# A graph kernel's projection, one matmul of 104 columns or two of 40 in the two column halves

## Chip, cores and metric

One core of a Trainium2 chip. The metric is the device time of one execution in microseconds (us), from the first to the last instruction of the program with what lies around it; lower is better. Three executions of the kernel before took 7150.02, 7162.17 and 7170.09 us (median 7162.17).

## What is computed

Two residual blocks of graph layers on 12500 nodes of 64 features with 200000 edges sorted by target: four layers in all. Cut to what matters:

```python
def spline_conv(x, src, dst, pseudo, W, root, bias, n):      # layers 0 and 1, nine matrices W[k]
    B = basis(pseudo)                                        # (edges, 9)
    msg = sum(B[:, k:k+1] * (x[src] @ W[k]) for k in range(9))
    return segment_sum(msg, dst, n) + x @ root + bias

def rgcn(x, edge_index, edge_type, W, root, bias):           # layers 2 and 3, eight matrices W[r]
    h = einsum('nd,rdf->rnf', x, W)
    return segment_sum(h[edge_type, src], dst, n) + x @ root + bias

h = relu(layernorm(x));  x = x + relu(spline2(relu(spline1(h))))
h = relu(layernorm(x));  x = x + rgcn2(relu(rgcn1(h)))
```

## The kernel before, in words

The kernel turns the order round: it first sums the source rows of each target node separately for each of the 9 (or 8) matrices and multiplies by the matrices afterwards. Edges come in tiles of 128, four tiles make a group (392 groups a layer), and a group's targets lie in a window of 40 nodes (`WINDOW = 40`). For a group, TensorE multiplies each tile's gathered rows (128 edges x 64 features, the stationary operand) by a table `T` (128 edges x 9 matrices x 40 nodes = 360 columns) which VectorE builds. `multiply` (line 801) puts even tiles into partitions 0 to 63 of the PSUM tile `A[par]` and odd tiles into partitions 64 to 127: the two column halves of the array. In layers 2 and 3 the first 8 groups are done that way too ("plain"), the other 384 are "routed": their rows come from rows made earlier by `feed` (line 867), which L1003 (full width) and L1007 (halves) multiply, and a few from a gather on GpSimd (L461), which L1022 multiplies.

ScalarE copies `A` into `A_sb` (L539). Two consecutive groups, `par` 0 and 1, form a pair: in `A_sb` (128 partitions x 9 x 104) the even group's 40 columns stand at 0 to 39 and the odd group's at 64 to 103; the 24 columns between stay zero. Then once per pair, in the program of the next even group:

- `project` (L803 to 811): `Z` (104 x 64 in the PSUM bank `ZY`, columns 384 to 447) = sum over k of `A_sb[:, k, :]` transposed (128 x 104) times `W_sb[l][:, k, :]` (128 x 64, the matrix twice, one below the other, which adds the halves of even and odd tiles), 9 or 8 matmuls in float32.
- ScalarE copies `Z` to `Z_sb` (L545); `spread` (L819) multiplies it by placing matrices `R` (40 x 128, from the two row halves of the array) into `F`, and VectorE adds `F` to the layer's output (`flush`, L1265).

The order on TensorE is written out by hand. In layers 0 and 1 (`trip_of`) an even group is: two `multiply`, `project` of the pair before, two `multiply`, `spread`; an odd one only its four `multiply`. Layer 0 also routes the groups for later: `count_in_block` and `fill` (L831 to L855) with VectorE steps L1270 to L1293 in between, which themselves wait for one another. In the routed part (`main_trip`) an even group is: L1003 x4, L1007 x4, `project`, `feed` half 0, L1022 x4, `spread`, `feed` half 1. The feeding goes on for 280 of 384 groups (`FEED_TRIPS`), which are 140 pairs; the last 104 groups, 52 pairs, have none.

VectorE waits before it builds `T` of a group (`build`, L1240 to L1251; L1451 and L1455 in the routed part) until TensorE has finished `A` two groups earlier, since `T` has two buffers. GpSimd gathers rows by an indirect DMA per tile (L450, 8 per pair in layers 0 and 1; L461, 4 per pair in the routed part) into a ring of six (eight) groups.

Of the kernel before, what the change touches and what calls it, by code (L numbers as in the profile page):

```python
# [13 lines left out]
NODES, EDGES, D = 12500, 200000, 64  # L14
# [4 lines left out]
WINDOW = 40  # L19
# [10 lines left out]
LAYER_K = [SPLINE_K, SPLINE_K, RELATIONS, RELATIONS]  # L30
# [42 lines left out]
def gnn_kernel(nc, x, src, dst, attr, etype, weights, roots, biases, out):  # L73
    ctx = ExitStack()
    with ctx:
        def sb(name, shape, dt=FP32):
            return ctx.enter_context(nc.sbuf_tensor(name, shape, dt))
# [35 lines left out]
        W_sb = [wide3[:, l * SPLINE_K * D:(l + 1) * SPLINE_K * D].rearrange("p (k f) -> p k f", f=D) for l in range(2)]  # L113
# [20 lines left out]
        A_sb = sb("A_sb", [P, SPLINE_K, PAIR])  # L134
# [68 lines left out]
        Z = ZY[0:PAIR, 2 * PARTSW:2 * PARTSW + D]  # L203
# [556 lines left out]
        def _(eng):  # L760
# [43 lines left out]
            def project(l, n, cell=None):  # L804
                eng.wait_ge(s_A_sb, n + (LEAD + 2))
                if cell is not None:
                    eng.wait_ge(s_Y_sb[1], cell + ((l - 2) * CELLS + 1))
                for k in range(LAYER_K[l]):
                    last = eng.matmul(Z, A_sb[:, k, :], W_sb[l][:, k, :],  # L809
                                      start=(k == 0), stop=(k == LAYER_K[l] - 1))  # L810
                last.then_inc(s_Z, 1)

            def spread(k, n, at):
# [71 lines left out]
            for l in range(LAYERS):  # L885
# [30 lines left out]
                def trip_of(n, k, w, tile0, route, first, m):  # L916
                    for place in range(RING):
                        par = place % 2
                        eng.wait_ge(s_A_sb, n + (place + LEAD - 1))
                        eng.wait_ge(s_T, n + (place + 1))  # L920
                        eng.wait_ge(s_rows[place][0], w * 32 + 32)
                        multiply(l, par, GROUP, 0, rows[:, place, 0, :])
                        multiply(l, par, GROUP, 1, rows[:, place, 1, :])
                        if not par:
                            project(l, n + (place - 2))
                        eng.wait_ge(s_rows[place][1], w * 32 + 32)
                        multiply(l, par, GROUP, 2, rows[:, place, 2, :])
                        multiply(l, par, GROUP, 3, rows[:, place, 3, :]).then_inc(s_A, 1)
                        if not par:
                            spread(k + (place // 2 - 1), n + (place - 2), (place // 2 - 1) % 3)  # L930
                        if route:
                            ring = place % QRING
                            count_in_block(m + place, ring, par, True, not (first and place == 0))
                            if not (first and place == 0):
                                fill(m + place, ring, par, tile0 + (place - 3) * GROUP, True, not (first and place < 3))
                    eng.reg_add(groups, groups, RING)
                    eng.reg_add(pairs, pairs, RING // 2)
                    eng.reg_add(trips, trips, 1)

                with eng.Fori(0, sweep_count(eng)):  # L940
# [11 lines left out]
                    if l == 0:  # L952
                        n = eng.snap(groups, min_val=DUMMY + 2, max_val=LAST_N)
                        k = eng.snap(pairs, min_val=1, max_val=LAST_N)
# [3 lines left out]
                        k = eng.snap(pairs, min_val=1, max_val=LAST_N)  # L958
# [6 lines left out]
                        with eng.Fori(0, TRIPS - 2) as trip:  # L965
                            n = eng.snap(groups, min_val=DUMMY + 2, max_val=LAST_N)
                            k = eng.snap(pairs, min_val=1, max_val=LAST_N)
# [6 lines left out]
                    else:  # L974
                        with eng.Fori(0, TRIPS if l < 2 else plain_trips(eng)):
                            n = eng.snap(groups, min_val=DUMMY + 2, max_val=LAST_N)
                            k = eng.snap(pairs, min_val=1, max_val=LAST_N)
                            w = eng.snap(trips, min_val=0, max_val=LAST_N)
                            trip_of(n, k, w, None, False, False, None)
                    n = eng.snap(groups, min_val=DUMMY + 2, max_val=LAST_N)  # L980
                    k = eng.snap(pairs, min_val=1, max_val=LAST_N)
                    project(l, n - 2)
                    spread(k - 1, n - 2, 2)
                    if l == 0:
# [6 lines left out]
                if l >= 2:  # L991
                    r = l - 2

                    def main_trip(n, k, g0, feeds, first):
                        for place in range(UNROLL):
# [16 lines left out]
                            if not par and not (first and place == 0):  # L1012
                                project(l, n + (place - 2), g0 + (EARLY + place) if feeds else CELLS)
# [19 lines left out]
                    k = eng.snap(pairs, min_val=1, max_val=LAST_N)  # L1033
                    main_trip(n, k, 0, True, True)
                    for feeds, t0, t1 in ((True, 1, FEED_TRIPS), (False, FEED_TRIPS, MAIN_TRIPS)):
                        with eng.Fori(0, t1 - t0) as trip:
                            n = eng.snap(groups, min_val=DUMMY + 2, max_val=LAST_N)
                            k = eng.snap(pairs, min_val=1, max_val=LAST_N)
# [3 lines left out]
                    k = eng.snap(pairs, min_val=1, max_val=LAST_N)  # L1042
# [4 lines left out]
        def _(eng):  # L1047
            steps = [0]

            def step(ins):  # L1050
                steps[0] += 1
                ins.then_inc(s_v, 1)

            def settled():
                eng.wait_ge(s_v, steps[0])
# [28 lines left out]
                                          op0=MUL, op1=ADD))  # L1084
            step(eng.memset(all_one[:, :], 1.0))
            step(eng.memset(slots_raw[:, :, :], 0.0))
            step(eng.memset(block_i[:, 0:DUMMY], BLOCKS))
            settled()
            step(eng.memset(A_sb[:, :, :], 0.0))
# [428 lines left out]
```

## Time and profile before

| | |
|---|---|
| median of three executions | 7162.17 us |
| profiled execution, whole | 7154.26 us |
| its span, first to last instruction | 7152.5 us |
| PE busy / weight loads | 6243.8 us (87%) / 3790.7 us (53%) |
| VectorE / ScalarE / GpSimd busy | 4668.2 / 3298.3 / 4482.5 us |
| granted TensorE clock, mean | 0.790 |
| `project`, matmul records | 7056 (layers 0, 1), 6272 (layers 2, 3) |

The profile has a page of the whole execution and views of its trace: busy time by stretch (with the TensorE clock that was granted), who waited for whom, the chain of work that ended last, and the instructions in order of time. Times in rows are us from the span's start. In the timeline a row is a run of instructions of one line, with the start of the first, the time that they cover, and in brackets the idle time of the engine before it; matmuls overlap, so from one row's start to the next row's start is the time that a run really holds the engine. In the chain of work the durations are cut where the next piece takes over.

### The profile page before, as it was taken

The numbers are of one execution on the slowest core, as the hardware profiler recorded it, in microseconds if no ns is written. First come the engines' busy times: TensorE is split into PE (matmuls) and PEld (weight loads), VectorE is DVE, ScalarE is ACT, GpSimd is POOL, SyncE is SP. The second block draws the span as 40 slices with busy tenths as digits, with TensorE's granted clock in tenths as the row PEclk, the third lists the DMA queues.
The fourth block names the chain that finished last, engine by engine and source line by source line (L and its number), as shares of the span: only waits on it lengthen the run. The fifth ranks groups of instructions, "written<-read, shape, count | busy, mean of one in ns | idle before, by whom it ended". The sixth has DMA issues, their size and how long they took to land.

```text
span 7152.5 us, 165621 instructions
## 1 busy us (share of the span) xinstructions
PE 6243.8 (87%) x44686; PEld 3790.7 (53%) x44686; DVE 4668.2 (65%) x8820; ACT 3298.3 (46%) x9852; POOL 4482.5 (63%) x4738
## 2 busy tenths in 40 slices
PE   5888888888888888888888856999999859999998
PEld 3555555555555444444444433666665535666655
DVE  6777776776776444444444453888888827888887
ACT  4555555555553222222222235666663355666643
POOL 5766676776675777777777750555556514555565
PEclk8777777777777666666666655999999959999999
DMA  3111111111112111111111134555553254555533
GB/s 105 26 24 24 24 24 24 25 24 24 24 24 57 26 26 26 26 26 26 26 26 26 26 104 134 143 142 142 142 141 75 76 158 125 141 142 142 142 86 81
DMA packets 451058, 502.48 MB, mean 70 GB/s; under 512 B 119416, under 2 KB 370296, under 8 KB 450488
## 3 DMA queue, kind: packets, MB, share of 16 engines
q0 software_dynamic: 150912, 154.84, 12.9%
q1 hardware_dynamic: 212280, 231.30, 11.5%
q10 hardware_dynamic: 87808, 115.66, 4.9%
q8 instruction: 26, 0.43, 0.0%
q14 instruction: 32, 0.26, 0.0%
HBM read 366.17 MB, written 139.11 MB: 71 GB/s over the span
## 4 chain that ended last, share of the span: by engine, by line
PE 57%; POOL 19%; issue 12%; DVE 5%; DVEq 3%; ACT 2%; ACTq 1%; DMA 0%; POOLq 0%; SPq 0%; PEldq 0%
POOL rows L450 19%; PE ZY L809 16%; PE A L801 10%; PE A L1022 7%; PE A L1003 6%; PE F L819 5%; PE A L1007 4%; PE ZY L867 2%; PE G L867 2%; DVEq L1261 2%; PE C L831 2%; PE C L833 2%; ACT wide L584 1%; PE G L848 1%; ACTq L590 1%
## 5 line engine op out<-in xcount | busy, mean ns | idle before, releaser
L450 POOL DMA_INDIRECT rows<-table,index x3168 | 2990.9, 944 | 1118.5 <-issue 946.8
L461 POOL DMA_INDIRECT rows_p<-table,index_p x1536 | 1448.6, 943 | 1347.7 <-ACT index_p L735 1072.0
L801 PE MATMUL A<-T,rows 128*64 128x360 f32 (+1 forms) x6336 | 1800.3, 679 | 318.1 <-DMA rows<-table,index 284.0
L1451 DVE TENSOR_TENSOR T<-C,slots_raw 98x1280 bf16<-98x1280 f32 x768 | 1145.7, 1492 | 354.9 <-PE A L1022 352.4
L1251 DVE TENSOR_TENSOR T<-N,coef 128x1440 f32<-128x1440 f32 (+1 forms) x784 | 1296.1, 1653 | 82.3 <-DVE coef L1244 0.5
L539 ACT ACTIVATE A_sb<-A 128x360 f32<-128x360 f32 (+1 forms) x1568 | 707.2, 451 | 1343.5 <-PE A L801 1126.6
L1240 DVE TENSOR_TENSOR N<-N,rel 128x160 f32<-128x160 f32 (+1 forms) x784 | 260.4, 332 | 1402.5 <-PE A L801 1395.4
L809 PEld LDWEIGHTS ZY<-wide,A_sb 128*104 128x104 f32 x7056 | 986.9, 236 | 340.8 <-issue 273.2
L809 PE MATMUL ZY<-wide,A_sb 128*104 128x64 f32 x7056 | 1051.4, 326 | 0.8 <-ACT A_sb L539 0.6
L545 ACT ACTIVATE Z_sb<-ZY 104x64 f32<-104x64 f32 x784 | 175.7, 224 | 1582.9 <-PE ZY L809 1582.9
L801 PEld LDWEIGHTS A<-T,rows 128*64 128x64 f32 x6336 | 457.2, 179 | 834.7 <-issue 399.1
L819 PEld LDWEIGHTS F<-Z_sb,R 40*128 40x128 f32 x6272 | 497.5, 222 | 527.4 <-issue 526.4
L809 PEld LDWEIGHTS ZY<-W,A_sb 128*104 128x104 f32 x6272 | 607.7, 172 | 105.5 <-issue 63.9
L809 PE MATMUL ZY<-W,A_sb 128*104 128x64 f32 x6272 | 661.6, 259 | 2.2 <-ACT A_sb L539 2.2
L1455 DVE TENSOR_TENSOR T<-C,spill_raw 128x640 f32<-128x640 f32 x768 | 625.9, 815 | 0.0
L819 PE MATMUL F<-Z_sb,R 40*128 40x64 f32 x6272 | 616.2, 324 | 3.3 <-ACT Z_sb L545 2.5
L1265 DVE TENSOR_TENSOR H<-F,H 128x128 f32 x1576 | 452.3, 287 | 208.9 <-DVE H L1265 173.1
L1003 PE MATMUL A<-T,wide 98*128 98x320 bf16 x3072 | 546.8, 300 | 41.6 <-issue 24.6
L1022 PE MATMUL A<-T,rows_p 128*64 128x320 f32 x3072 | 578.8, 455 | 0.0
L562 ACT ACTIVATE rows_p<-rows_p,spill_at 128x128 f32<-128x128 f32 x1536 | 487.2, 389 | 83.9 <-DVE spill_at L1293 83.9
L555 ACT ACTIVATE R<-R_square,one 104x256 f32<-104x256 f32 x784 | 393.5, 502 | 166.1 <-ACT wide L584 166.1
L584 ACT ACTIVATE wide<-G 96x384 bf16<-96x384 f32 x784 | 376.5, 480 | 185.0 <-PE G L867 175.0
(166 smaller groups left out, 6303.7 us busy)
## 6 DMA issues: line engine op xcount, KB each, us to landing
y<-wide ACTq DMA_DIRECT2D x784, 144.0 KB
wide<-y SPq DMA_DIRECT2D x768, 147.0 KB
wide<-loc SPq DMA_DIRECT2D x784, 96.0 KB
rows<-table,index POOLq DMA_INDIRECT x3168, 2.4
rows_p<-table,index_p POOLq DMA_INDIRECT x1536
table<-H SPq DMA_DIRECT2D x16, 640.0 KB, 3.9
H<-x SPq DMA_DIRECT2D x2, 3136.0 KB, 11.2
table<-x SPq DMA_DIRECT2D x4, 960.0 KB, 10.1
```

What stands on the lines that cost most here:

```text
L450: eng.indirect_dma_start(rows[:, place, t, :], None, table[l], bass.IndirectOffsetOnAxis(ap=index[:, place, t:t + 1], axis=0),).then_inc(s ...
L461: eng.indirect_dma_start(rows_p[:, place, t, :], None, table[l], bass.IndirectOffsetOnAxis(ap=index_p[:, place, t:t + 1], axis=0),).then_i ...
L539: eng.activation(at[0:height, :, :], A[par][0:height, 0:ks * WINDOW].rearrange("p (k n) -> p k n", n=WINDOW), ACT.Copy)\
L562: eng.activation(O_square[:, t, :], ordinal_c[:, :], ACT.Square, bias=spill_at[:, par, t:t + 1], scale=-1.0).then_inc(s_O_square, 1)
L801: return eng.matmul(A[par][half * D:(half + 1) * D, 0:LAYER_K[l] * WINDOW], rows_t, T[:, par, t, 0:LAYER_K[l] * WINDOW], start=(t < 2), st ...
L809: last = eng.matmul(Z, A_sb[:, k, :], W_sb[l][:, k, :], start=(k == 0), stop=(k == LAYER_K[l] - 1))
L819: last = eng.matmul(F[par][:, i * D:(i + 1) * D], R[par * D:par * D + WINDOW, at, i * P:(i + 1) * P], Z_sb[par * D:par * D + WINDOW, :], s ...
L1003: eng.matmul(at[:, 0:REL_W], rows_y[0:BLOCKS, p, s * PARTSW:s * PARTSW + 2 * D], TB[0:BLOCKS, par, s, :], start=(s == 0), stop=False, skip ...
L1022: last = eng.matmul(at[u * D:(u + 1) * D, 0:REL_W], rows_p[:, place, u, :], TP[:, par, u, :], start=False, stop=True, skip_group_check=True)
L1251: eng.tensor_tensor(made, S[par][:, 0:tiles, :].unsqueeze(2).to_broadcast([P, tiles, ks, WINDOW]), coef[:, par, 0:tiles, :].unsqueeze(3).t ...
L1451: eng.tensor_tensor(TB[0:BLOCKS, par, :, :], line[0:BLOCKS, :].unsqueeze(1).to_broadcast([BLOCKS, SLOTS, REL_W]), slot_keys[0:BLOCKS, bass ...
L1455: eng.tensor_tensor(TP[:, par, :, :], line.unsqueeze(1).to_broadcast([P, SPILL, REL_W]), spill_keys[:, bass.ds(at, 1), :].rearrange("p a s ...
```

## The change

`project` issues, for each k, two matmuls instead of one: 40 columns of the even group into rows 0 to 39 of `Z`, then 40 columns of the odd group into rows 64 to 103, both with the same moving operand. The zero columns between are no longer multiplied, so rows 40 to 63 of `Z`, which ScalarE still copies, are cleared once at the start.

```diff
                 for k in range(LAYER_K[l]):
-                    last = eng.matmul(Z, A_sb[:, k, :], W_sb[l][:, k, :],
-                                      start=(k == 0), stop=(k == LAYER_K[l] - 1))
+                    for par in range(2):
+                        last = eng.matmul(Z[par * D:par * D + WINDOW, :], A_sb[:, k, par * D:par * D + WINDOW],
+                                          W_sb[l][:, k, :], start=(k == 0), stop=(k == LAYER_K[l] - 1))
                 last.then_inc(s_Z, 1)
...
             step(eng.memset(slots_raw[:, :, :], 0.0))
+            step(eng.memset(Z, 0.0))
             step(eng.memset(block_i[:, 0:DUMMY], BLOCKS))
```

## Rows read from the trace of the kernel before

**Rows 1.** Page, part 2: TensorE busy and its granted clock, 40 slices.
```profile
PE   5888888888888888888888856999999859999998
...
PEclk8777777777777666666666655999999959999999
```
**Rows 2.** Busy by stretch: layer 0, layer 1, layer 2 routed with feeding and without.
```profile
core 0: us, PE busy (x) PEld busy (x) DVE busy (x) ACT busy (x) POOL busy (x), PEclk, DMA share, GB/s
200.00:2000.00 1800.00, 1594.54 (x11955) 1007.60 (x11956) 1264.22 (x3326) 1041.13 (x3485) 1259.91 (x1337) 0.74 0.14 24
2400.00:4100.00 1700.00, 1444.27 (x7144) 788.81 (x7144) 793.55 (x1363) 372.00 (x1193) 1285.00 (x1362) 0.63 0.15 26
4500.00:5360.00 860.00, 860.00 (x7403) 528.79 (x7402) 704.83 (x1058) 531.44 (x1454) 498.38 (x529) 1.00 0.56 142
5370.00:5660.00 290.00, 273.51 (x2358) 169.01 (x2356) 238.79 (x294) 103.02 (x342) 182.94 (x194) 1.00 0.31 73
```
**Rows 3.** Waits, layer 1 (2400 to 4100): us in total, times, longest.
```profile
POOL rows L450 <- issue: 415.1, 1362, 0.3
```
**Rows 4.** Busy by stretch, two neighbouring pairs of layer 0 (columns of rows 2).
```profile
1005.20:1017.50 12.30, 12.30 (x73) 7.71 (x73) 7.38 (x21) 5.83 (x21) 7.73 (x9) 0.52 0.12 22
1017.50:1027.20 9.70, 7.05 (x74) 4.58 (x72) 7.57 (x21) 6.73 (x22) 7.36 (x8) 1.00 0.17 27
```
**Rows 5.** Chain of work in layer 0 (start us, us, what).
```profile
1005.18 3.31 PE ZY L809 x18
1008.49 1.40 PE A L801 x4
1009.89 1.05 PE F L819 x8
...
1012.37 2.60 PE A L801 x8
...
1017.52 1.79 PE ZY L809 x18
```
**Rows 6.** Timeline of PE, layer 2 routed, without feeding.
```profile
5501.65 0.46 PE L1007 MATMUL A<-T,wide 98*64 98x320 bf16 x4
5501.95 0.71 PE L1022 MATMUL A<-T,rows_p 128*64 128x320 f32 x4
5502.97 0.70 PE L1003 MATMUL A<-T,wide 98*128 98x320 bf16 x4 [0.32 <-issue]
5503.60 0.46 PE L1007 MATMUL A<-T,wide 98*64 98x320 bf16 x4
5503.99 1.68 PE L809 MATMUL ZY<-W,A_sb 128*104 128x64 f32 x16
5505.60 0.76 PE L1022 MATMUL A<-T,rows_p 128*64 128x320 f32 x4
```
**Rows 7.** Timeline of PE, layer 3 routed, with feeding.
```profile
6500.47 0.46 PE L1007 MATMUL A<-T,wide 98*64 98x320 bf16 x4
6500.86 1.68 PE L809 MATMUL ZY<-W,A_sb 128*104 128x64 f32 x16
6502.37 0.33 PE L867 MATMUL G<-wide 128*96 x2
...
6506.97 0.33 PE L1007 MATMUL A<-T,wide 98*64 98x320 bf16 x2
```
**Rows 8.** Timeline of PE, layer 0: the smallest matmuls.
```profile
1500.74 0.17 PE L838 MATMUL C<-over,before 128*128 128x4 f16 x1
1500.77 0.17 PE L839 MATMUL C<-over,all_one 128*128 128x2 f16 x1
1500.80 0.16 PE L840 MATMUL C<-over,all_one 128*128 128x1 f16 x1
```
**Rows 9.** Waits, layer 2 routed with feeding (4500 to 5360).
```profile
DVE T L1451 <- PE A L1022: 128.2, 133, 1.0
```
**Rows 10.** Timeline of DVE, layer 2 routed, without feeding: two successive waits.
```profile
5500.64 1.49 DVE L1451 TENSOR_TENSOR T<-C,slots_raw 98x1280 bf16<-98x1280 f32 x1 [0.79 <-PE A L1022]
...
5506.57 1.49 DVE L1451 TENSOR_TENSOR T<-C,slots_raw 98x1280 bf16<-98x1280 f32 x1 [0.85 <-PE A L1022]
```

## The prediction, made before the changed kernel was run

> **What bounds the kernel now.** I read the page's slices first, then busy time by stretch, then the waits and the timeline of each stage. TensorE looks like the bound everywhere (8 or 9 tenths of nearly every slice), but its clock shows three regimes [rows 1]; each stage has its own price for a saved microsecond of TensorE.
>
> Layers 2 and 3, routed part. PE is busy in all of 860 us at the full granted clock, 2.4 GHz [rows 2]. A pair of groups takes 6.50 us while feeding is on (start to start of the same L1007, [rows 7]). VectorE has one real wait per pair, for PE: 128.2/133 = 0.96 us [rows 9]. So PE is the bound and VectorE needs 6.50 - 0.96 = 5.54 us. Without feeding a pair takes 5.93 us (5500.64 to 5506.57, [rows 10]), and PE has a hole of 0.32 us ahead of L1003 in each [rows 6]. That hole does not free the projection: VectorE waits for the even group's `A` (0.79 and 0.85 us, [rows 10]), then builds `T`, then PE does L1003, L1007, `project`, L1022 and so releases VectorE again. The projection lies inside this loop, and what it loses the loop loses, down to VectorE's 5.93 - 0.85 = 5.08 us.
>
> Layer 1. GpSimd issued 1362 gathers in 1700 us, one in 1.248 us, and each of them had only its issue gap before it (1362 times, 415.1 us in all, never over 0.3) [rows 2, 3]. GpSimd is full: 8 gathers of a pair take 9.98 us. PE is busy 85% at a mean clock of 0.63 and waits for it.
>
> Layer 0. 1337 gathers in 1800 us, one in 1.346 us [rows 2], so some 10.75 us a pair against the same floor of 9.98. Pairs alternate: one at half clock (0.52, 1.2 GHz nearly throughout) in which PE is busy all of its 12.3 us, then one at 2.4 GHz of 9.7 us with PE busy for 7.05 [rows 4]. PE sets the first; in the second it waits for VectorE's routing steps and for rows.
>
> By the same 2 cycles a column, a projection record has 64 x 2 / 1.2 = 107 ns of streaming and 104 x 2 / 1.2 = 173 ns of weight load. 18 of them hold PE for 3.31 us at half clock [rows 5]: 18 x 0.173 = 3.12 plus 0.19. At full clock they hold it for 1.79 us, and 16 for 1.61 us (5503.99 to 5505.60, [rows 6]) or 1.51 us when L867, of full width as well, follows [rows 7]. The difference of 0.10, less the rounding, is the change of shape: 0.09 us at 2.4 GHz. So 16 steps hold 1.51 us, with some 0.05 us for the start 0.0915 us each (0.087 by the cycles, 0.005 over). The projection is bound by weight loads, of which 24 columns in 104 are zeros, and its 64 columns of streaming are hidden.
>
> The price of a change of shape stands also in L1007, four records in halves: 0.30 us when L1022, halves too, follows and 0.39 when the full-width projection does [rows 6]. At half clock I take 0.14 us: 0.20 less the 0.05 of a run's start.
>
> The Trainium skill says that changing the tiling mode drains TensorE ("TensorEngine Tiling (Array Packing)", Key Properties); the 0.30 against 0.39 us agrees. It also says, under "TensorE: Matmul & The Clock Gate", Part 3, that a weight load overlaps matmuls in flight only when the row group differs. The two new halves share all rows, so by that rule loads would be bare. The trace speaks against it: the old projection has one row group, and its 107 ns of streaming already vanish behind 173 ns of load. What that rule would give stands as a rival below.
>
> **What it costs after.** Each k has two float32 matmuls, 4 records instead of 2, in pairs that lie in different halves. A step of two records streams 64 columns in both halves at once (107 ns at half clock, 53 at full) and loads 40 columns in each (67 and 33 ns). The trace shows that halves stream at once (L801), that a load of 64 columns behind a step of L801 adds nothing (the 0.60 us above), and that loads of two row halves run at once: L819's eight records of 128-column weights take 1.05 us [rows 5] = 4 x 0.213 + 0.20, where eight loads in turn would be 1.7. It does not show whether loads of two column halves run at once. Bounds of a step: 107 ns if they do, 133 if they don't (58 and 72 ns at full clock, with the 5 ns over). I take the lower, since L801's streams prove two separate ways from the same 128 partitions into the halves. Issue hardly binds: the smallest matmuls start 30 ns apart [rows 8], two in 60 ns, against a step of 107, or 58 at full clock, which at worst becomes 60.
>
> L801, L1007 and L1022 use the same halves, so ahead of the projection no change of shape is left, nor behind it where L801 or L1022 follows. Where L867 follows, one comes back behind it.
>
> - Half clock, 18 records: before 3.31 + 0.14 ahead = 3.45; after 18 x 0.107 + 0.05 = 1.98. Saved 1.47 us.
> - Full clock, 18: before 1.79 + 0.09 = 1.88; after 18 x 0.058 + 0.05 = 1.09. Saved 0.79.
> - Full clock, 16, L1022 follows: 1.61 + 0.09 = 1.70; after 0.98. Saved 0.72.
> - Full clock, 16, L867 follows: 1.51 + 0.09 = 1.60; after 0.98 + 0.09 = 1.07. Saved 0.53.
>
> **The sum by stage.** Layers 2 and 3: 140 pairs with feeding go from 6.50 to 5.97 us, above VectorE's 5.54 and GpSimd's 4 x 1.248 = 4.99; 140 x 0.53 = 74. 52 pairs without go from 5.93 to 5.21, above VectorE's 5.08; 52 x 0.72 = 37. Two layers: 2 x 111 = 223 us. What is late next there is VectorE, with 0.1 to 0.4 us a pair in hand.
>
> Layer 0: 195 pairs. Two neighbours take 12.3 + 9.7 = 22.0 us here, 21.5 by the mean of the gathers. Taking 1.47 off the one and 0.79 off the other gives 19.2, below the two pairs of gathers, 19.95. So GpSimd becomes the bound, the gain is capped at 10.75 - 9.98 = 0.77 us a pair (150 us), and since the clock's swing lets neither engine be full all the time I take 0.65: 127 us.
>
> Layer 1: nothing, GpSimd hides all of it. The cover holds, since PE only gets shorter. Layers 2 and 3 have four projections each around their plain groups, at either clock: 8 x (0.79 to 1.47), say 8 us. The memset costs nothing I can tell: one among ten in the setup, under 0.5 us even if nothing covers it.
>
> Sum: 223 + 127 + 8 = 358 us. The profiled execution took 7154.3, 8 us below the median; 7162 - 358 = 6804.
>
> **Rivals.**
> - Loads of the column halves take turns (step 133 or 72 ns). Saved at full clock: 0.31 with L867 behind, 0.50 without, 2 x (140 x 0.31 + 52 x 0.50) = 139 us; layer 0: 1.0 and 0.54 off two neighbours, just the floor, some 100 us. 7162 - 240 = 6922. For it: no row excludes it. Against: L819's loads from two row halves overlap.
> - The clock takes layer 0's gain. With less to do, PE is idle sooner and is granted 2.4 GHz less often; layer 1, with PE busy 85%, has 0.63 against 0.74 [rows 2]. At half clock throughout, a pair of layer 0 would take 12.3 - 1.47 = 10.8 us, no less than now. Then only 223 + 8 are left: 6931. Against it: at half clock PE would be busy all the time, and such stretches are followed by full clock now [rows 4].
> - Slower: for short streams the halves take turns, or bare loads cost as much (the skill's row-group rule gives a step of 67 + 107 = 174 ns at half clock, as long as now, if the halves at least load and stream together; if not even that, it is this case or worse). Then a step of two records is 2 x 107 = 213 ns against 173, and 117 against 92. Full clock: 16 x 0.117 + 0.05 = 1.92, +0.41 a pair with L867 behind, +0.22 without, 2 x (57 + 11) = 138 us; layer 0 +0.44 on the half-clock pairs and +0.2 on part of the others, some 55; layer 1 about 10, as PE passes GpSimd's pace at half clock. 7162 + 203 = 7365. It decides from a step of 0.173 (0.092) upward. Against it: L801, L1007 and L1022 show no such turn-taking at 320 and 360 columns.
> - No effect beyond noise: the two effects cancel, as the row-group rule's 174 ns would make them but for the saved changes of shape. 7150.
>
> **Chances.** Forecast 0.68; loads in turns 0.12; clock 0.10; slower 0.08; no effect 0.02. The range: below, GpSimd's floor in layer 0 (150) and steps without the 5 ns (2 x 192 x 16 x 0.005 = 31 more) give 412, 6750; above it takes in both partial rivals, 6940. It leaves out 0.10. A measurement of this kernel can tell about 0.3% (21 us) from no change; faster by more than that 0.90, within 0.02, slower 0.08.
>
> **What would show it.** Right: 36 records per projection in layers 0 and 1 that hold PE for about 1.1 us at full clock and 2.0 at half; L809 x32 for 1.0 us; L1007 ahead of the projection 0.30 instead of 0.39; pairs of 5.97 and 5.2 us; VectorE's wait for L1022 down from 0.96 to about 0.4; in layer 0 one gather in 1.25 to 1.28 us; layer 1 unchanged to a few us. Wrong: L809's steps at 72 or 117 ns; layer 0's gathers still 1.34 us apart with a lower clock; new waits of PE for `T` in the routed part; a granted clock below 1.00 there.

## The result, and the profile after

The changed kernel took 6725.93 us (median of four executions, 6725.54 to 6727.86) against 7156.86 for the kernel before (7150.02 to 7170.09): a ratio of 0.9398, 95% interval 0.9383 to 0.9413, or 431 us less. I had forecast 358 us less; the time lies 24 us below the range. Direction and mechanism held, the size did not: too little was forecast, in layer 0 above all. 5 of those 24 us are the median of the kernel before, which is 7156.86 us here and was 7162.17 in the forecast.

The page's slices of the changed kernel, against [rows 1]:

```profile
PE   5777878787776766667666664899999958999998
...
PEclk9888888878887677777777765799999958999999
```

TensorE is less busy in most of the first 24 slices, and its granted clock there is mostly higher, not lower. By stretch, in the columns of [rows 2]: layer 0, layer 1, layer 2 with feeding and without.

```profile
200.00:2000.00 1800.00, 1424.08 (x16257) 874.66 (x16259) 1378.08 (x3611) 1134.35 (x3787) 1360.60 (x1443) 0.83 0.15 26
2400.00:3900.00 1500.00, 1038.04 (x9014) 546.45 (x9012) 701.66 (x1203) 327.99 (x1053) 1134.01 (x1202) 0.71 0.15 26
4330.00:5100.00 770.00, 770.00 (x9362) 458.83 (x9360) 692.41 (x1041) 511.64 (x1430) 490.28 (x521) 1.00 0.64 156
5120.00:5360.00 240.00, 226.01 (x3044) 137.43 (x3040) 230.05 (x286) 99.64 (x332) 179.74 (x191) 1.00 0.36 86
```

In layer 0 GpSimd now issues 1443 gathers in 1800 us, one in 1.247, the pace that only layer 1 had before (one in 1.248, [rows 2]). With feeding PE is still busy all the time. Without it VectorE is busy for 230 of 240 us: it has become the bound there. With feeding VectorE's wait for PE ahead of `T` has shrunk from 0.96 us ([rows 9]) to 48.5/126 = 0.38, as expected.

Where the time went, measured from the first to the last `spread` of each layer (196 of them) in both traces:

| | before, us | after, us | less | forecast |
|---|---|---|---|---|
| layer 0 | 2090.0 | 1925.4 | 164.6 | 127 |
| layer 1 | 1928.4 | 1929.6 | -1.2 | 0 |
| layer 2 | 1241.8 | 1111.2 | 130.6 | 111 |
| layer 3 | 1241.4 | 1113.3 | 128.1 | 111 |
| between and around the layers | 650.9 | 644.4 | 6.5 | 8, with the plain groups |

The projection in PE's timeline, without feeding (against [rows 6]) and with feeding (against [rows 7]):

```profile
5204.17 0.70 PE L1004 MATMUL A<-T,wide 98*128 98x320 bf16 x4 [0.27 <-issue]
5204.81 0.46 PE L1008 MATMUL A<-T,wide 98*64 98x320 bf16 x4
5205.10 1.06 PE L810 MATMUL ZY<-W,A_sb 128*40 128x64 f32 x32
5206.00 0.71 PE L1023 MATMUL A<-T,rows_p 128*64 128x320 f32 x4
```
```profile
6200.01 0.46 PE L1008 MATMUL A<-T,wide 98*64 98x320 bf16 x4
6200.30 1.06 PE L810 MATMUL ZY<-W,A_sb 128*40 128x64 f32 x32
6201.30 0.37 PE L868 MATMUL G<-wide 128*96 x2
...
6205.93 0.46 PE L1008 MATMUL A<-T,wide 98*64 98x320 bf16 x4
```

Lines behind `project` have moved by one or two (L1007 is L1008, L1022 is L1023, L1451 is L1453). Start to start of the next line, 32 records hold PE for 0.90 us (5205.10 to 5206.00) where 16 held it for 1.61, and 1.00 where L868 follows (before 1.51). L1008 ahead of it takes 0.29 instead of 0.39 us: no change of shape. The pair with feeding takes 6205.93 - 6200.01 = 5.92 us, before 6.50.

At half clock, in layer 0, the same run holds PE for 1080.17 - 1078.26 = 1.91 us (3.31 before, [rows 5]):

```profile
1078.26 2.16 PE L810 MATMUL ZY<-wide,A_sb 128*40 128x64 f32 x36
1080.17 1.44 PE L801 MATMUL A<-T,rows 128*64 128x360 f32 x4
```

The one instruction more in the setup, the clearing of `Z`, takes VectorE 0.11 us.

### The profile page after: what moved, and what is told of

It reads as the page before. It is cut to its first block, busy times and chain, and to the rows that moved or that the text cites. A ratio compares the mean times of both kernels' runs of the same rounds, so it can differ in the third digit from the quotient of the medians.

```text
span 6723.9 us, 192278 instructions
## 1 busy us (share of the span) xinstructions
PE 5360.0 (80%) x58014; PEld 3170.6 (47%) x58014; DVE 4667.0 (69%) x8821; ACT 3278.4 (49%) x9852; POOL 4483.9 (67%) x4738
## 4 chain that ended last, share of the span: by engine, by line
POOL 40%; PE 28%; issue 20%; DVE 5%; DVEq 2%; ACT 2%; ACTq 1%; POOLq 1%; DMA 0%; PEldq 0%; SPq 0%
POOL rows L450 40%; PE A L1023 6%; PE A L1004 5%; PE ZY L810 4%; PE A L1008 3%; PE G L868 3%; PE F L820 3%; PE ZY L868 3%; DVEq L1263 2%; ACT wide L584 2%; DVE T L1457 1%; ACTq L590 1%; PE A L801 1%; DVE H L1267 1%; PE F L781 1%
## 5 line engine op out<-in xcount | busy, mean ns | idle before, releaser
L450 POOL DMA_INDIRECT rows<-table,index x3168 | 2992.0, 944 | 972.9 <-issue 961.4
L801 PE MATMUL A<-T,rows 128*64 128x360 f32 (+1 forms) x6336 | 1690.5, 620 | 830.8 <-DMA rows<-table,index 802.8
L1453 DVE TENSOR_TENSOR T<-C,slots_raw 98x1280 bf16<-98x1280 f32 x768 | 1145.6, 1492 | 110.0 <-PE A L1023 108.1
L801 PEld LDWEIGHTS A<-T,rows 128*64 128x64 f32 x6336 | 410.1, 167 | 1319.0 <-DMA rows<-table,index 849.4
L810 PEld LDWEIGHTS ZY<-wide,A_sb 128*40 128x40 f32 x14112 | 730.9, 169 | 241.5 <-issue 228.1
L810 PE MATMUL ZY<-wide,A_sb 128*40 128x64 f32 x14112 | 733.7, 286 | 0.6 <-ACT A_sb L539 0.6
L820 PEld LDWEIGHTS F<-Z_sb,R 40*128 40x128 f32 x6272 | 445.3, 200 | 503.5 <-issue 502.5
L1023 PE MATMUL A<-T,rows_p 128*64 128x320 f32 x3072 | 573.8, 452 | 0.0
L820 PE MATMUL F<-Z_sb,R 40*128 40x64 f32 x6272 | 553.5, 298 | 3.8 <-ACT Z_sb L545 2.5
L868 PE MATMUL G<-wide 128*96 (+1 forms) x1568 | 328.6, 297 | 159.7 <-ACT wide L584 84.7
L584 ACT ACTIVATE wide<-ZY 96x384 bf16<-96x384 f32 x784 | 376.8, 481 | 122.5 <-PE ZY L868 121.6
```

What stands on the lines that cost most here:

```text
L450: eng.indirect_dma_start(rows[:, place, t, :], None, table[l], bass.IndirectOffsetOnAxis(ap=index[:, place, t:t + 1], axis=0),).then_inc(s ...
L584: eng.activation(y_sb[0:SPAN, p, half * 2 * PARTSW:(half + 1) * 2 * PARTSW], Y[half][0:SPAN, 0:2 * PARTSW], ACT.Copy).then_inc(s_Y_sb[half ...
L801: return eng.matmul(A[par][half * D:(half + 1) * D, 0:LAYER_K[l] * WINDOW], rows_t, T[:, par, t, 0:LAYER_K[l] * WINDOW], start=(t < 2), st ...
L810: last = eng.matmul(Z[par * D:par * D + WINDOW, :], A_sb[:, k, par * D:par * D + WINDOW], W_sb[l][:, k, :], start=(k == 0), stop=(k == LAY ...
L820: last = eng.matmul(F[par][:, i * D:(i + 1) * D], R[par * D:par * D + WINDOW, at, i * P:(i + 1) * P], Z_sb[par * D:par * D + WINDOW, :], s ...
L868: last = eng.matmul(Y[half][0:SPAN, i * PARTSW:(i + 1) * PARTSW], pick[:, p, slot * SPAN:(slot + 1) * SPAN], parts[:, bass.ds(b, 1), :].re ...
```

## The experiments

The theory after the result: the projection was bound by weight loads. In two halves, loads and streams of both halves run at once, so that it is bound by 64 columns of streaming, and it no longer changes the array's shape; this comes through wherever PE is in the critical loop and stops at GpSimd's gathers in layers 0 and 1. The main rivals: the gain is only the shorter load; loads take turns; layer 0 is bound by something else. Runs 7 and 9 are medians of four executions, all others a single one; the four of the changed kernel lay within 2.3 us. Times of layers are taken from the first to the last `spread`, as above.

**1. The halves apart in the order.**

```diff
-                for k in range(LAYER_K[l]):
-                    for par in range(2):
+                for par in range(2):
+                    for k in range(LAYER_K[l]):
```

> The same 18 (16) small matmuls, but all k of the even group first, then all k of the odd group, so that neighbours in the order lie in the same column half. Theory A (the halves overlap only because matmuls for different halves stand next to each other in the order): each record streams alone, 107 ns at half clock and 56 at full; a projection holds PE for 32 x 0.056 = 1.79 us in the routed part instead of 0.90, pairs there go from 5.92 to about 6.7 us with feeding, the whole to 6726 + 2 x (140 x 0.8 + 52 x 0.9) = about 7040, plus some of layer 0 (3.85 us a projection at half clock), 7100. Rival B (the hardware reorders across the halves by itself, or the gain came from shorter weight loads alone): 0.90 to 1.0 us and 6726.

7201.11 us, slower than the kernel before (7160.4 us beside it). The projection holds PE for 1.69 us, with feeding, and a pair takes 6.63 us:

```profile
5105.41 1.76 PE L810 MATMUL ZY<-W,A_sb 128*40 128x64 f32 x32
5107.10 0.37 PE L868 MATMUL G<-wide 128*96 x2
```

Theory A holds in its mechanism. Each record starts 56 ns after the one before it; in the changed kernel two start within 4 ns of each other, and the next two 52 to 56 ns later. The hardware did not bring the halves together over a distance of eight matmuls (16 records). It does look a few records ahead. Around the turn from one half to the other, the records start 0.67, 0.68, 0.73, 0.76, 0.78, 0.82 and 0.84 us after the first: two rows side by side, 55 to 56 ns apart but for one gap of 86. Taken by this spacing, the first record of the odd half starts ahead of the last three of the even half. Behind the projection it is the same without feeding: the first record of L1023, which goes to the even half, starts ahead of the projection's last three.

```profile
5510.06 0.48 PE L1023 MATMUL A<-T,rows_p 128*64 128x320 f32 x1
5510.11 0.33 PE L810 MATMUL ZY<-W,A_sb 128*40 128x64 f32 x3
```

My slower rival assumed such turn-taking at a higher price, 1.92 us; whether the change gains or loses depends on this order alone. The whole was expected at 7040 to 7100 us and is 100 us above that. The miss lies in layer 0: 2126 us, 201 more than in the changed kernel and 36 more than before the change, where I had put "some". Layers 2 and 3 take 1247 us each, 6 more than before the change (with feeding a pair is longer, without it is 5.73 us and shorter than before). Why layer 0 loses so much was not followed up.

**2. 64 columns in each half.**

```diff
-PAIR = D + WINDOW
+PAIR = 2 * D
...
-                        last = eng.matmul(Z[par * D:par * D + WINDOW, :], A_sb[:, k, par * D:par * D + WINDOW],
+                        last = eng.matmul(Z[par * D:par * D + D, :], A_sb[:, k, par * D:par * D + D],
```

> Both matmuls load 64 columns instead of 40 (A_sb and Z are 128 wide, the 24 columns more are zeros); streaming is unchanged. Theory A (weight loads of the two column halves run at once, and a step is bound by the longer of load and stream): load 53 ns, stream 53 ns at full clock, so nothing changes: 0.90 us in the routed part, 6726. Rival B (the loads take turns and only hid so far): two loads are 107 ns, a projection in the routed part 1.7 us, whole about 7030.

6744.11 us, 18 more than changed. The projection holds PE for 1.03 us (5004.46 to 5005.49) instead of 1.00:

```profile
5004.46 1.10 PE L810 MATMUL ZY<-W,A_sb 128*64 128x64 f32 x32
5005.49 0.37 PE L868 MATMUL G<-wide 128*96 x2
```

Loads in turn would have given 1.7 us. So loads of the two column halves run at once, which no row of before showed, and A holds but for 2 ns a step. A step with load and stream of equal length (53 ns each) costs 58 ns; with the 40-column load it costs 56. The Trainium skill's rule that a load overlaps matmuls in flight only in another row group ("TensorE: Matmul & The Clock Gate", Part 3) is contradicted here: both halves use all rows. The same Part of the Trainium skill also lets a load go ahead when it targets the background weight buffer; no run here shows which buffer a load takes.

**3. One matmul of 66 columns at full width.** Of the odd group's 40 columns 38 are left out.

```diff
-                    last = eng.matmul(Z, A_sb[:, k, :], W_sb[l][:, k, :],
+                    last = eng.matmul(Z[0:D + 2, :], A_sb[:, k, 0:D + 2], W_sb[l][:, k, :],
```

> The kernel before with one matmul of 66 columns per k, which still takes the full width of the array; the odd group's other 38 columns are left out. It takes the weight loads down and leaves the changes of shape. Load 66 x 2 / 2.4 = 55 ns. Theory A (the changed kernel saves by two things, shorter loads and no change of shape): the projection steps at about 60 ns and holds PE 16 x 0.060 + 0.05 = 1.0 us where L867 follows, with 0.23 from L1007 to it instead of 0.13; pairs with feeding 6.50 - 0.52 = 5.99 us, without 5.40 (0.3 more than changed), whole about 6726 + 2 x (140 x 0.06 + 52 x 0.25) = 6770. Rival B (the change of shape is free and the step of 56 ns comes from the halves alone): a step of 92 ns as before, 7157, or equal to the changed kernel, 6726.

6841.31 us:

```profile
5054.58 0.46 PE L1007 MATMUL A<-T,wide 98*64 98x320 bf16 x4
5054.98 1.17 PE L809 MATMUL ZY<-W,A_sb 128*66 128x64 f32 x16
5055.98 0.33 PE L867 MATMUL G<-wide 128*96 x2
```

The projection holds PE for 1.00 us, and L1007 ahead of it for 0.40 against 0.29 in the changed kernel. (The expectation's 0.23 and 0.13 us for this are misread; the difference is as it says.) Pairs take 6.00 and 5.38 us; both were expected (5.99 and 5.40). Run 2 had loads of nearly the same length, 64 columns, and steps of 58 ns against 60 here, but L1008 ahead of its projection took 0.30 us. So the 0.10 us belongs to the change from halves to full width and not to the length of the load.

Of the 431 us, 316 come with the shorter weight load at full width; the halves bring the other 115. Most of these are the changes of shape and the starts behind them: run 2, with nearly the same step, is 97 us below this one. By stage the 115 are 33 and 31 us in layers 2 and 3 and 51 in layer 0 (1976.6 us against 1925.4). Layer 0, where I had expected nothing, makes 51 of the 71 us by which the whole missed 6770; the other 20 are in layers 2 and 3. This run leaves out 38 of the columns that the kernel needs. A full-width matmul with all 80 columns side by side was not tried. By its load (80 x 2 / 2.4 = 67 ns, plus 5) it would hold PE for about 1.2 us, an estimate, so against a kernel with the right result the halves are worth more than these 115 us.

**4. The change in layers 2 and 3 alone.**

```diff
-                    for par in range(2):
-                        last = eng.matmul(Z[par * D:par * D + WINDOW, :], A_sb[:, k, par * D:par * D + WINDOW],
+                    for lo, hi in (((0, PAIR),) if l < 2 else ((0, WINDOW), (D, PAIR))):
+                        last = eng.matmul(Z[lo:hi, :], A_sb[:, k, lo:hi],
```

> The change in layers 2 and 3 alone. Theory A (gains add up by stage, layer 0 gave 165 us, layer 1 nothing): 6726 + 165 = 6891; layer 0 again at 10.72 us a pair and a granted clock of 0.74. Rival B (part of layer 0's or 1's behaviour comes from elsewhere in the program): anything 20 us off.

6892.8 us. The stages add up; layer 0 is back at 2086.2 us and a granted clock of 0.74, layer 1 at 0.63.

**5 and 6. Half of the gathers in layers 0 and 1**, in the changed kernel and in the one before. The sums are then of other rows.

```diff
-                            for t in range(GROUP):
+                            for t in (0, 2):
...
-                        eng.wait_ge(s_rows[place][0], w * 32 + 32)
+                        eng.wait_ge(s_rows[place][0], w * 16 + 16)
...
-                        multiply(l, par, GROUP, 1, rows[:, place, 1, :])
+                        multiply(l, par, GROUP, 1, rows[:, place, 0, :])
...
```

> The changed kernel with half of the gathers in the groups of layers 0 and 1 (tiles 0 and 2 of each group; tiles 1 and 3 reuse their rows, so the sums are of other rows). GpSimd's floor of 9.98 us a pair falls to 5.0. Theory A (after the change GpSimd is the bound of layers 0 and 1): both get faster, layer 1 to what PE needs, some 8.3 us a pair at half clock or less, layer 0 to 9 us or less; layers 2 and 3 unchanged. Rival B (after the change layer 0 is bound by the routing steps on VectorE or by PE at half clock): layer 0 stays near 9.9 us a pair and only layer 1 moves.

> The kernel before with the same half of the gathers. Theory A (GpSimd hid the change's gain in layer 1 and capped it in layer 0): here PE is the bound of both layers, at some 9.8 us or less in layer 1 and 10.5 or less in layer 0, and against the run above layer 1 differs by 0.9 to 1.5 us a pair, 170 to 300 us, where with all gathers it differed by nothing. Rival B (layer 1's time is not GpSimd's): layer 1 stays at 9.98 us a pair.

| | layer 0 | layer 1 |
|---|---|---|
| before, all gathers | 2090.0 | 1928.4 |
| before, half | 2087.1 | 1138.8 |
| after, all | 1925.4 | 1929.6 |
| after, half | 1900.9 | 965.6 |

(us from first to last `spread`; whole kernels 6366.07 and 5737.29 us.) Layer 1 shrinks by 790 us in the kernel before and by 964 in the changed one: GpSimd's gathers set its time in both. The change is now worth at least 173 us there, 0.89 us a pair, just under the 0.9 to 1.5 expected. It is a lower bound, because in the changed kernel GpSimd is full again: 561 gathers in 700 us (first row below), one in 1.248, which is 4.99 us a pair, and the pair takes 4.96. That 0.89 is also about what PE saves on a projection at full clock (which both had there) does not show that PE sets the pace. Theory A is shown for layer 1 as far as GpSimd hid a gain; how large that gain is without GpSimd stays open.

Layer 0 decides against half of my argument. Before the change GpSimd was no bound at all there (3 us; 10.70 us a pair, where I had expected 10.5 or less), and after it GpSimd costs 24 us: without it layer 0 is at 9.75 us a pair. The waits point at VectorE's routing steps as what sets that, but no run took them away. Changed kernel with half of the gathers, layer 1 and layer 0 by stretch, and the wait that was largest among those of PE in layer 0 (us, times, longest):

```profile
2200.00:2900.00 700.00, 627.61 (x8464) 351.64 (x8460) 638.80 (x1130) 307.90 (x989) 529.09 (x561) 1.00 0.14 26
300.00:1900.00 1600.00, 1233.53 (x14653) 803.96 (x14649) 1234.89 (x3251) 1020.97 (x3416) 612.31 (x650) 0.84 0.07 13
```
```profile
PE C L832 <- DVE spill_at L1295: 344.1, 162, 3.1
```

The two limits lie so close together that rival B of the fifth run (layer 0 near 9.9 whatever GpSimd does) is nearer the truth for it than theory A (9 or less).

**7. Feed behind L1023.** If a change of shape has a price, fewer of them in the routed part should pay again.

```diff
-                            if feeds:
-                                ...
-                                feed(l, cell, b, p, 0)
                             eng.wait_ge(s_rows_p[place], ...)
                             for u in range(SPILL):
                                 last = eng.matmul(at[u * D:(u + 1) * D, 0:REL_W], rows_p[:, place, u, :], ...)
                             last.then_inc(s_A, 1)
+                            if feeds:
+                                ...
+                                feed(l, cell, b, p, 0)
...
-                            if feed:
-                                evacuate_Y(l, g0 + (EARLY + place), place % YRING, 0)
                             evacuate_A(l, n + place, par, False)
                             if feed:
+                                evacuate_Y(l, g0 + (EARLY + place), place % YRING, 0)
                                 evacuate_Y(l, g0 + (EARLY + place), place % YRING, 1)
```

> The changed kernel with the first half of feed moved behind L1023 in the routed part, and on ScalarE the copy of A ahead of the copies of Y, so that L1008, the projection and L1023, all in column halves, stand next to each other. Theory A (each change of the array's shape costs PE 0.09 us at full clock and 0.04 at the next run's start): one pair saves two or three changes, 0.28 to 0.4 us of 5.92, until VectorE's 5.54 us is reached; 280 pairs x 0.3 = 85 us, whole about 6645. Rival B (the copy of Y now comes later and the feed or the next projection waits for it): 6726 or more, with waits of L810 for ScalarE L584.

6671.18 us, ratio to the kernel before 0.9326 (0.9311 to 0.9342), against 0.9398 for the changed kernel: 55 us better, and the best version here. Pairs with feeding take 5.75 us. 30 us of the expected 85 are missing, and part of rival B is there: in about half of the pairs (35 of some 70 in 400 us) L809 waits up to 0.3 us for ScalarE's copy of Y out of the bank that `Z` shares; below it starts 0.44 us after L1007 instead of 0.29 (wait: us, times, longest, 4600 to 5000):

```profile
4703.50 0.46 PE L1007 MATMUL A<-T,wide 98*64 98x320 bf16 x4
4703.94 1.09 PE L809 MATMUL ZY<-W,A_sb 128*40 128x64 f32 x32
```
```profile
PEld ZY L809 <- ACT wide L584: 10.2, 35, 0.3
```

The edit moves two things together, the feed and ScalarE's order, so it supports a price for the change of shape without measuring it alone. In that trace VectorE has almost no idle time either, so I took it for the bound. Two runs tested that.

**8. Half of VectorE's comparison L1327.** The picks of two of four slots are left out.

```diff
-                eng.tensor_scalar(pick[:, p, :], locs[:, p, :], nth[:, 0:1], ...
+                eng.tensor_scalar(pick[:, p, 0:2 * SPAN], locs[:, p, 0:2 * SPAN], nth[:, 0:1], ...
```

> The version with feed behind L1023, with VectorE's comparison L1327 over 192 of its 384 columns (the picks of two of four slots are left out, which makes VectorE's work per pair shorter by 0.3 to 0.4 us and nothing else). Theory A (with feed moved behind, VectorE is the bound of the routed part with feeding, which is why only 55 of the 85 us came): pairs go from 5.75 to 5.45 or to PE's own need, about 5.6, whole about 6671 - 280 x 0.15 to 0.3 = 6590 to 6630. Rival B (ScalarE's copies or PE are the bound): 6671.

6669.58 us: nothing. The edit took less than I had counted on: the comparison's mean fell from 391 to 322 ns, 0.14 us a pair and not 0.3 to 0.4. Even so, with VectorE as the bound, 280 pairs would have lost 39 us. Instead VectorE's wait for PE came back (17.1 us in 53 times, 4600 to 5000) and the pair stayed at 5.75. The theory fell. That PE, with its wait for the copy of Y, sets the pair is what is left; no run took that wait away.

**9. The comparison between the two builds of T**, in place of behind them.

```diff
+                            if feeds:
+                                pick_nodes(l, g0 + (EARLY + place), place % YRING)
                             eng.tensor_tensor(TP[:, par, :, :], ...).then_inc(s_T, 1)
-                            if feeds:
-                                pick_nodes(l, g0 + (EARLY + place), place % YRING)
```

> The version with feed behind L1023, with VectorE's comparison of 16-bit values placed between the two builds of T instead of behind them. Its mean there rose from 309 to 391 ns. Theory A (it is lengthened where it falls together with a certain part of a gather on GpSimd, and another place changes that): back to 310 to 350 ns, pairs 5.75 to 5.62, whole about 6640. Rival B (it is as long in any place, or T comes later and PE waits for it): 6671 or more.

6672.8 us, ratio 0.9324 (0.9309 to 0.9340): no change, though the comparison did fall back (count, busy us, mean ns, in the version of run 7 and in this one):

```profile
L1327 DVE TENSOR_SCALAR wide<-wide,nth 128x384 bf16<-128x384 f16 x139 | 54.3, 391 | 0.0
```
```profile
L1327 DVE TENSOR_SCALAR wide<-wide,nth 128x384 bf16<-128x384 f16 x139 | 43.2, 311 | 0.0
```

With another place in the order its duration falls, as expected, but it is not on the path.

## Why the prediction was wrong

**What bounds the kernel.** Right for layers 1, 2 and 3. For layer 0 "PE sets the first pair, in the second it waits for routing steps and rows" was right, except that run 6 shows no part of GpSimd there before the change (3 us), so the rows cost it next to nothing.

**The projection's cost.** The model of 2 cycles a column was right: 1.91 us at half clock is 18 x 0.106. Two small terms were too high, and no run shows them where I had put them. I had kept 0.05 us for the start of a run, but that start belongs to the change of shape: without one ahead, 0.90 / 16 = 0.056 us is the whole price of a step, exit included. And I had a step of 58 ns, carrying the 5 ns over from load-bound steps; 58 was measured with a load as long as the stream (run 2), 56 where only the stream binds. So a projection holds PE for 0.90 and 1.00 us, not 0.98 and 1.07, and 0.29 instead of 0.39 for L1008 ahead of it. Saved: 0.81 and 0.62, not 0.72 and 0.53. With feeding 0.58 of the 0.62 reached the pair: 5.92 us, forecast 5.97. The missing 0.04 is the start of the run that now follows the change of shape: L868 holds PE for 0.30 us there, and as L867 it held it for 0.26.

**Without feeding** the mean of 50 pairs fell by 0.85 us, from 5.89 to 5.04, forecast 5.21. PE saves 0.81 of it in the projection; the other 0.04 was not traced. The loop through VectorE and PE was read rightly. VectorE's floor of 5.08 was read 0.05 too high and is now reached: its 230 us in 240 stand above, and in its timeline the one wait left is for its own result.

```profile
5201.85 1.49 DVE L1453 TENSOR_TENSOR T<-C,slots_raw 98x1280 bf16<-98x1280 f32 x1
5203.26 0.81 DVE L1457 TENSOR_TENSOR T<-C,spill_raw 128x640 f32<-128x640 f32 x1
5203.99 0.28 DVE L1267 TENSOR_TENSOR H<-F,H 128x128 f32 x1
5204.48 0.29 DVE L1267 TENSOR_TENSOR H<-F,H 128x128 f32 x1 [0.21 <-DVE H L1267]
5204.72 1.49 DVE L1453 TENSOR_TENSOR T<-C,slots_raw 98x1280 bf16<-98x1280 f32 x1
```

Both together: 259 us in layers 2 and 3 and 6.5 around the layers, against 223 and 8 (the plain groups' share): 34 of the 71 us by which the profiled executions differ from the forecast of 358.

**Layer 0** is the step that failed, the term of 127 us in the sum: 165 measured, 38 of those 71 us. GpSimd did become the bound there, as forecast; the gain up to that bound was sized too low, in two parts.

- The share, 23 us. I took 0.65 of the capped 0.77 us a pair, since the clock's swing would let neither engine be full all the time. GpSimd is full all the time: one gather in 1.247 us. The granted clock rose from 0.74 to 0.83, and a rival in which it falls had a chance of 0.10.
- The cap, 15 us. I took 195 x 0.77 = 150 us, as if all 8 x 195 = 1560 gathers lay between the first and the last `spread`. The ring of six groups lets GpSimd gather ahead of the first one, so only 1536 lie between (rows below, L450 alone, before and after). At 1.2485 us each, and 7.6 us from the last gather to the last `spread`, they make 1925.3 us; measured are 1925.4. Before the change that last stretch was 28.6 us: GpSimd was far ahead. Layer 1, paced by GpSimd before and after, had it in plain sight: 1928 us, not 195 x 9.98 = 1946. Read from it, the cap was 2090 - 1928 = 162 us.

```profile
104.00:2194.00 2090.00, 1448.94 (x1536) 0.74 0.14 24
103.10:2029.10 1926.00, 1449.59 (x1536) 0.83 0.15 26
```

**The rivals.** Loads in turns: refuted by run 2. The clock: it rose. Slower: did not happen, but run 1 shows that it was one loop order away.

**The range.** Its best end was 412 us: 150 for layer 0 and 262 for all the rest. The rest came to 264 us, so that part of the end held, partly by luck: it took 5 ns off each step (31 us in all) where the trace has 2, and this covered the 0.05 us of start (384 pairs: 19 us). Of the 24 us by which the time lies below the range, 15 are the cap of layer 0 and 5 the median before.

## What to carry to other kernels

A float32 matmul with more weight columns than columns of streaming (104 against 64 here) was bound by the load. Where such a weight splits into two parts of up to 64 columns, two matmuls in the two column halves, alternating in the order, cost one stream instead of one load (0.90 us for 1.61). Issued half after half they cost more than before (a pair with feeding took 6.63 us for 6.50). The cap that another engine sets is best read from a stage which that engine already paces, not from its pace times a count; when its work is cut to lay a gain bare, look whether it is full again at the new pace. And runs of the same array shape should stand next to each other: each change cost about 0.10 us ahead of it and 0.04 to 0.05 at the start behind it.

## What was not expected of the hardware

- The granted clock rose where PE became less busy: layer 0 from 0.74 to 0.83 with PE busy 79% instead of 89%, layer 1 from 0.63 to 0.71 with 69% instead of 85%. Over the same two stages it was 0.81 and 0.83 in run 1, 0.84 and 0.70 in run 2, 0.79 and 0.73 in run 3, and 0.74 and 0.63 where layers 0 and 1 kept the old projection (run 4). In layer 1 of runs 5 and 6, with half of the gathers, it was 1.00 with PE busy 90 and 91%. So it moves with the form of the projection and with the gathers, and the busy share alone does not tell in which direction. What does was not settled.
- Weight loads of the two column halves overlap, though the rows are the same (run 2), and a record can start ahead of up to three earlier ones that go to the other half (run 1).
- VectorE's comparison of 16-bit values takes 309 ns in the changed kernel and 391 on average (up to 504) in the version of run 7, and 311 again at another place of the order. That it is lengthened by falling together with a part of GpSimd's gather was only argued.

Not tried: moving the projection behind L1023 altogether. ScalarE's copy of `Z` and the second half of feed use one PSUM bank, and how they would meet there is open.
